# A histogram's one-hot columns, laid out in groups of four edges

**Trace summary.** How to read it: one execution, slowest core, us unless ns; L and a number is a source line. 1 busy time by engine, 2 the same in 40 slices (tenths; PEclk the granted TensorE clock), 3 DMA queues, 4 the chain that set the end, 5 groups by cost and what they waited for, 6 DMA issues and landing times. The chain is left out here.

```text
span 3834.8 us, 81094 instructions
## 1 busy us (share of the span) xinstructions
PE 2593.5 (68%) x8615; PEld 1471.8 (38%) x8615; DVE 2998.0 (78%) x9476; ACT 2290.4 (60%) x9987; POOL 2362.6 (62%) x2269
## 2 busy tenths in 40 slices
PE   2999779655000277777777777777777777777787
PEld 2788667433000133333333333333333333333354
DVE  8554675789602499999989999899889999988688
ACT  0100001222000388888888898898888888888676
POOL 3320230037467777777777777777777777777545
PEclk9965667867555699999999999999999999999799
DMA  1210112526851488888888888888888888888944
GB/s 35 67 39 28 45 45 77 101 88 183 258 158 25 116 247 243 243 243 244 244 238 243 247 251 242 237 252 244 239 240 246 243 247 241 244 237 221 178 134 138
DMA packets 384358, 699.01 MB, mean 182 GB/s; under 512 B 67526, under 2 KB 253030, under 8 KB 384152
## 3 DMA queue, kind: packets, MB, share of 16 engines
q0 software_dynamic: 153088, 492.76, 46.5%
q1 hardware_dynamic: 218506, 204.47, 16.9%
q10 hardware_dynamic: 12702, 1.10, 0.7%
HBM read 619.59 MB, written 78.70 MB: 182 GB/s over the span
## 5 line engine op out<-in xcount | busy, mean ns | idle before, releaser
L940 POOL DMA_INDIRECT kv<-kv_rows,idx x1698 | 1797.0, 1058 | 550.5 <-issue 378.4
L992 ACT ACTIVATE pv<-kv,s 128x33 f32<-128x33 f32 x6792 | 1621.8, 310 | 56.5 <-ACT s L986 35.6
L1054 PE MATMUL sum_ps<-pv,ident 128*128 128x264 f32 x1698 | 619.5, 447 | 661.4 <-DVE pv L842 660.6
L802 DVE TENSOR_TENSOR prod<-kv,q 128x512 f32<-128x512 f32 x849 | 587.1, 692 | 174.4 <-DMA kv<-kv_rows,idx 163.1
L1054 PEld LDWEIGHTS sum_ps<-pv,ident 128*128 128x128 f32 x1698 | 258.7, 192 | 1020.8 <-DVE pv L842 1020.5
L1058 PE MATMUL sum_ps<-pv,ident 128*128 128x264 f32 x1698 | 593.5, 432 | 74.9 <-DVE pv L850 65.4
L1056 PE MATMUL sum_ps<-pv,ident 128*128 128x264 f32 x1698 | 608.1, 441 | 37.9 <-ACT pv L992 21.2
L809 DVE TENSOR_REDUCE s<-prod 128x16 f32<-128x512 f32 x849 | 576.1, 679 | 8.3 <-issue 0.3
L513 PE MATMUL hist_ps<-hots 125*98 125x128 bf16 x1600 | 372.0, 408 | 123.5 <-DVE hots L179 123.5
L513 PEld LDWEIGHTS hist_ps<-hots 125*98 125x98 bf16 x1600 | 370.2, 258 | 125.0 <-issue 68.9
L1056 PEld LDWEIGHTS sum_ps<-pv,ident 128*128 128x128 f32 x1698 | 266.0, 192 | 344.0 <-ACT pv L992 335.8
(11 more groups left out here) (167 smaller groups left out, 2772.4 us busy)
## 6 DMA issues: line engine op xcount, KB each, us to landing
q<-q_perm SPq DMA_DIRECT2D x849, 128.0 KB
kv<-kv_rows,idx POOLq DMA_INDIRECT x1698
kv_rows<-kv_st SPq DMA_DIRECT2D x98, 260.0 KB, 3.4
xt_sb<-in_xT SPq DMA_DIRECT2D x98, 128.0 KB, 3.3
node_rows<-q_st SPq DMA_DIRECT2D x98, 128.0 KB, 3.6
x_perm<-hots SPq DMA_DIRECT2D x1, 12544.0 KB, 40.1
q_perm<-kv_st SPq DMA_DIRECT2D x98, 128.0 KB, 1.9
x<-x_perm SPq DMA_DIRECT2D x98, 128.0 KB, 2.0
```

Of the source, the lines that this page charges most:

```text
L802: dve.tensor_tensor(prod[:, :, :], kv[:, j, :, 0:D], q[:, j, :].unsqueeze(1).to_broadcast([P, G, D]), ALU.mult).then_inc(prod_made, 1)
L940: pool.indirect_dma_start(out=kv[:, j, g, :], out_offset=None, in_=kv_rows, in_offset=bass.IndirectOffsetOnAxis(ap=idx[:, j, g:g + 1], axi ...
L992: last = act.activation(pv[:, b, V * VW + at_h:V * VW + at_h + HD + 1], kv[:, j, V, D + at_h:D + at_h + HD + 1], ACT.Copy, scale=s[:, b, V ...
L1054: pe.matmul(sum_ps[b][:, 0:VW], ident[:, :], pv[:, b, g * VW:(g + 1) * VW], start=g == 0, stop=False)
```

**Old kernel.**

- time, median of 3 runs: 3833.63 us (3820.27 to 3846.54)
- the profiled execution, its span: 3834.8 us
- VectorE busy: 2998.0 us (78%)
- TensorE busy, products: 2593.5 us (68%)
- GpSimd busy: 2362.6 us (62%)
- ScalarE busy: 2290.4 us (60%)
- first histogram product starts, last one starts: 69.0 us, 617.9 us

**Computes.**

```python
def _L0_gnn_ref(h, row, col, Wq, bq, Wk, bk, Wv, bv, Wo, bo):
    N = h.shape[0]                                   # 12500; 8 heads of 32
    q = (h @ Wq.T + bq).reshape(N, HEAD_DIM, HEADS) * scaling
    k = (h @ Wk.T + bk).reshape(N, HEAD_DIM, HEADS)
    v = (h @ Wv.T + bv).reshape(N, HEAD_DIM, HEADS)
    s = jnp.einsum('edh,edh->eh', q[row], k[col])
    m = jax.ops.segment_max(s, row, num_segments=N)
    e = jnp.exp(s - m[row])
    z = jax.ops.segment_sum(e, row, num_segments=N)
    attn = e / z[row]
    out = jax.ops.segment_sum(attn[:, None, :] * v[col], row, num_segments=N)
    return out.reshape(N, -1) @ Wo.T + bo
...
    x = _layernorm(x + _L0_gnn_ref(x, src, dst, ...), axis=-1)
```

**Patch.** Before, a digit value had a row of 320 adjacent elements, one for each edge position of the chunk, so that the elements of one edge position, which a product reads as its columns, are 320 elements (640 bytes) apart. Now four edge positions form a group: within a group the four elements of one value are adjacent, then come the four of the next value. A product's columns are 4 elements (8 bytes) apart, and an instruction that makes the elements of one value writes 80 runs of 4 elements, 98 x 8 = 784 bytes apart in the high matrix and 128 x 8 = 1,024 bytes in the low one. Numbers, order and sizes of the instructions and the buffer's size stay as they are.

```diff
--- before.py
+++ after.py
@@ -35,6 +35,7 @@
 CH = 320
 CHUNKS = EF // CH
 POOL_HOTS = 28
+GW = 4
 CLIP = 1022
 G = 2
 QR = 2 * R
@@ -78,13 +79,17 @@
         dst_sb = A[1][0:EP, 0:EF].bitcast(I32)
         hi_b, lo_b = sb("hi_b", [EP, EF], BF16), sb("lo_b", [EP, EF], BF16)
         hots = sb("hots", [P, (TILES + P) * CH], BF16)
-        hot_hi = hots[0:EP, 0:TILES * CH].rearrange("p (v e) -> p v e", e=CH)
-        hot_lo = hots[0:EP, TILES * CH:].rearrange("p (v e) -> p v e", e=CH)
+        hot_hi = hots[0:EP, 0:TILES * CH].rearrange("p (b v w) -> p b v w", v=TILES, w=GW)
+        hot_lo = hots[0:EP, TILES * CH:].rearrange("p (b v w) -> p b v w", v=P, w=GW)
         x_all = hots[:, 0:2 * TILES * D].bitcast(F32).rearrange("p (t d) -> p t d", d=D)
 
-        digit = hot_hi[:, 0:2 * EF // CH, :].rearrange("p v e -> p (v e)").bitcast(I32)
-        early_f = hot_lo[0:BP, :, :].rearrange("p v e -> p (v e)")
+        digit = hots[0:EP, 0:2 * EF].bitcast(I32)
+        early_f = hots[0:BP, TILES * CH:]
         bias_f, part = early_f[:, 0:2 * BW].bitcast(F32), early_f[:, 2 * BW:3 * BW]
+
+        def words(t, c):
+            return t[:, c * CH:(c + 1) * CH].rearrange("p (b w) -> p b w", w=GW)
+
         w_sb = sb("w_sb", [P, 2, PW])
         xt_sb = sb("xt_sb", [P, R, 2, P])
         kv_st, q_st = sb("kv_st", [P, R, KVW]), sb("q_st", [P, R, D])
@@ -174,9 +179,9 @@
                     if c:
                         dve.wait_ge(hot_used, c)
                     for v in range(P):
-                        dve.tensor_scalar(hot_lo[:, v, :], lo_b[:, c * CH:(c + 1) * CH], float(v), None, ALU.is_equal)
+                        dve.tensor_scalar(hot_lo[:, :, v, :], words(lo_b, c), float(v), None, ALU.is_equal)
                     for v in range(POOL_HOTS, TILES):
-                        last = dve.tensor_scalar(hot_hi[:, v, :], hi_b[:, c * CH:(c + 1) * CH], float(v), None, ALU.is_equal)
+                        last = dve.tensor_scalar(hot_hi[:, :, v, :], words(hi_b, c), float(v), None, ALU.is_equal)
                     last.then_inc(hots_made, 1)
 
                 keys = A[0][0:EP, 0:EF].bitcast(I32)
@@ -471,7 +476,7 @@
                     if c:
                         pool.wait_ge(hot_used, c)
                     for v in range(POOL_HOTS):
-                        last = pool.tensor_scalar(hot_hi[:, v, :], hi_b[:, c * CH:(c + 1) * CH], float(v), None, ALU.is_equal)
+                        last = pool.tensor_scalar(hot_hi[:, :, v, :], words(hi_b, c), float(v), None, ALU.is_equal)
                     last.then_inc(pool_hots_made, 1)
 
                 pool.wait_ge(nodes_ready, 1)
@@ -510,7 +515,7 @@
                     pe.wait_ge(hots_made, c + 1)
                     pe.wait_ge(pool_hots_made, c + 1)
                     for e in range(CH):
-                        last = pe.matmul(hist_ps[0:TILES, 0:P], hot_hi[:, :, e], hot_lo[:, :, e],
+                        last = pe.matmul(hist_ps[0:TILES, 0:P], hot_hi[:, e // GW, :, e % GW], hot_lo[:, e // GW, :, e % GW],
                                          start=c == 0 and e == 0, stop=c == CHUNKS - 1 and e == CH - 1)
                     last.then_inc(hot_used, 1)
```

**After the run.** Run time went down by 4.5%.

The kernel takes 3656.24 us (median of 4 runs, 3651.06 to 3661.22) against 3826.95 us before (4 runs), a ratio of 0.9549 with a 95% interval of 0.9519 to 0.9578. That is 171 us less; the interval holds 162 to 184 us. The profiled span is 3649.2 us. The four runs before lie 29 us apart, the four after 10 us.

The account below looks back on a forecast made before the run. The prediction took TensorE's counts, slowed by reading columns 640 bytes apart, to bound the first 618 us while VectorE waited. 5 x (74.4 - 28) = 232 us saved; 3833.6 - 232 + 6 = 3608 us, range 3575 to 3690.

Parts of the forecast that it names:

- Who waits for whom: First 618 us: VectorE idles 257.6 us behind five counts; nearly every microsecond off a count, down to 28, comes off that wait.
- The size of the count: TensorE's product with its load falls from 232.5 ns to 60 to 120, likely 88: 28 us a chunk, 232 us saved.
- the upper end of 120: Slowest estimate for TensorE's product with its load, 120 ns: 38.4 us a count and 180 us off the kernel.
- the 6 us: Added to the forecast sum after the 232 us saving; VectorE was expected to keep its writing rate, less a few us.
- The writers kept their pace: Making columns: VectorE keeps its rate, less a few us; rival, one element a cycle, 178 us more; slower kernel 0.04.
- The clock: TensorE's counts take 74.4 us at granted clocks 1.00 and 0.50, which points at reading columns 640 bytes apart.
- The rest: Everything behind 618 us hangs on VectorE's sort and shifts as it is.

**Why the prediction was right, and 48 us too low.**

**The main cause.** TensorE's reading of the one-hot columns set the pace of the counts, and VectorE waited for the counts. With columns 8 bytes apart instead of 640, a count of 320 edge positions went from 74.4 to 37.7 us; VectorE's idle time behind the five counts went from 257.6 to 74.2 us, 183.4 us less, of the 185.6 us between the two profiled executions. By the medians the kernel takes 171 us less. With 16 bytes from column to column a count took 73.9 us and the kernel 3823 us, as before the change (3827 us): what matters is that two columns share a piece of 16 bytes, and a step shorter than 640 bytes gains nothing by itself. The trace agrees in part with the Trainium skill: "SBUF — State Buffer", in its section on Door 1, gives 16-byte lines and a price for each new one, and these runs show a step at 16 bytes. It also lets one stride by 8 bf16 for free and gives two accesses to a line full bandwidth. Here a step of 8 bf16 was as slow as 320 (231.0 against 232.5 ns), and two to a line took 117.8 ns where four took 63 to 67. The measurement decides.

**Who waits for whom: right.** The prediction took each microsecond off a count, down to the sort work beside it (27 us), as a microsecond off VectorE's wait. 5 x (74.4 - 37.7) = 183.5 us against 183.4 measured. Two single runs between the old and the new layout keep to it: with only the stationary columns grouped the wait was 19.5 us less and the kernel 19 us faster, with only the moving ones 96.7 and 109 us.

**The size of the count: the term that was mis-sized.** The prediction priced a product with its load at 60 to 120 ns, most likely 88, so 28 us a count and 232 us off the kernel. It measured 117.8 ns and 37.7 us; five times the 9.7 us that this is above the guess is 48 us of wait still there. The guess came from a two-byte product with 256 columns side by side (0.12 us). It assumed that at 8 bytes fetching had stopped binding. It had not: at 4 and 2 bytes a product took 61 to 67 ns. That 117.8 ns still lay below the upper end of 120 is in part luck, as no price of fetching stood behind that end. So is the fit of the whole sum. With 37.7 us a count it gives 3833.6 - 183.5 + 6 = 3656 us, the measured median; but the 6 us were set aside for slower writers, which took about 1 us more over five chunks, and the median before the change is 3827 us with the fourth run, not 3833.6.

**How the two reads combine.** With only the 98 stationary columns grouped a product took 220.4 ns, with only the 128 moving ones 172.1 ns, and two products of 64 near columns with a far load each took 169 ns each (near: 8 bytes apart, far: 640). Load and product are fetched side by side, each at about 1.72 ns for a far column, and the longer sets the pace: 128 x 1.72 = 220, to which the figure is fitted, and 98 x 1.72 = 169, which tests it twice (reads that add up, at 1.03 ns a far and 0.52 a near column, would have made the last 134 ns). By the side-by-side rule, 8 bytes cost 64 pieces x 1.72 = 110 ns, and with both far 220 ns; measured were 117.8 and 232.5 ns. The 8 to 12 ns on top appear when both operands are laid out alike. That the two reads then hinder each other would fit, but was not tried, and the cause stays open. The same skill's "TensorE: Matmul & The Clock Gate", in its step-by-step section, says that TensorE has two independent read ports, one for each operand; the 220.4, 172.1 and 169 ns agree, while the 8 to 12 ns on top leave open how independent the ports are. This is why the worth of each half of the change depends on the other: grouping the stationary columns made a product 12 ns faster while the moving ones were far, and 54 ns faster (172.1 to 117.8) once they were near.

**The writers kept their pace: right.** The prediction saw a risk that VectorE, writing runs of 8 bytes, would fall to one element a cycle (178 us more). It took 44.4 us a chunk against 44.3, GpSimd 29.3 against 29.1 us. The risk is real for single elements: with runs of 2 bytes VectorE took 157 us a chunk and the kernel 4463 us. "Vector Engine (DVE) Microarchitecture Reference" of the Trainium skill (section 5.2) says that between runs of at least 8 aligned bytes any hop is free, which the 44.4 us bear out for this write. Runs of 4 bytes are shorter than that, and VectorE's 70 high-digit writes took 10.8 us with them against 10.7 with 8; here the measurement decides.

**The clock.** At the granted clock of 1.00 and of 0.50 a count took the same 74.4 us before, and with only the moving columns grouped the same 55.0 us at both. After the change it took 37.7 us at 1.00 and at 0.94; no run shows it at 0.50. The second count's clock went from 0.50 to 0.94 with the change and was 0.50 again with 16-byte steps, but the first count, at 1.00 in both kernels, gained as much as the second: the clock did not bring the gain.

**The rest** moved as a block, as foretold: counts first read at 435.9 us instead of 618.4, 182.5 us earlier, and the end 185.6 us earlier.

**What to carry to other kernels.**

If a stream of small products keeps the same pace at both clocks, look at the step between the columns of its operands. Price each operand alone by the pieces of 16 bytes that its columns touch, take the longer, and compare it with the pace of columns that lie close; here groups of four won, because finer ones (4 bytes) sped TensorE to 63 to 67 ns a product but left GpSimd waiting behind VectorE, and the kernel took 3701 us. A layout has a writer and a reader: price both, and also what the writers do to each other. Not tried: groups of two with VectorE as the only writer. By its 34.4 us for 198 writes, all 226 would take about 39 us a chunk (an estimate), less than the 44.4 us now, and with counts of 20 to 21 us most of the 74 us of wait could go too.

**What the runs showed of the hardware that was not expected.**

With groups of two edges (columns 4 bytes apart), GpSimd's first write of a chunk, from the second chunk on, lasted 34.7 us, as long as VectorE's 198 writes together (34.4 us), where its other 27 took 1.3 us each. With groups of one (2 bytes) it lasted 158.3 us beside VectorE's 156.8, the others 2.4 us each. With groups of four both engines advanced together: GpSimd's 28 writes took 30.8 us, and VectorE needed 33.9 us for its 128 beside them, against 23.8 us with groups of two, when GpSimd stood still. "SBUF — State Buffer" of the Trainium skill says that of GpSimd and a two-port VectorE operation one fully blocks the other. These rows show a block that outlasts a whole train of VectorE's instructions; whether they ran in a two-port mode no row says. Why runs of 8 bytes and more let GpSimd in between and shorter ones do not stays open.
